# The last step of an attention stage, the lead-in of a GRU, and its 128 steps written out in a row

**Profile.** How to read it: one execution, slowest core, us unless ns; L and a number is a source line. 1 busy time by engine, 2 the same in 40 slices (tenths; PEclk the granted TensorE clock), 3 DMA queues, 4 the chain that set the end, 5 groups by cost and what they waited for, 6 DMA issues and landing times.

```text
span 1206.2 us, 43928 instructions
## 1 busy us (share of the span) xinstructions
PE 1132.3 (94%) x16184; PEld 784.0 (65%) x16184; DVE 865.0 (72%) x3117; ACT 759.7 (63%) x2467; POOL 618.6 (51%) x939
## 2 busy tenths in 40 slices
PE   6988979999999889999999997999999999999997
PEld 3447845555555468778888786777777764566665
DVE  5974688999999878888888885555555555765654
ACT  0136879999999845555555554666666666655453
POOL 6012567888888734566555654333333332355545
PEclk9997999999999989999999998999999999899999
DMA  7000000000000000000000000000000000000000
GB/s 241 1 1 1 3 1 1 0 0 0 0 0 0 1 2 3 0 0 0 0 0 0 0 1 2 2 0 0 0 0 0 0 1 1 0 11 14 14 17 19
DMA packets 10834, 10.26 MB, mean 9 GB/s; under 512 B 9232, under 2 KB 9872, under 8 KB 10640
## 3 DMA queue, kind: packets, MB, share of 16 engines
q1 hardware_dynamic: 10768, 9.35, 2.6%
HBM read 7.25 MB, written 2.10 MB: 8 GB/s over the span
## 4 chain that ended last, share of the span: by engine, by line
PE 65%; ACT 21%; DVE 6%; issue 4%; POOL 2%; DMA 0%; SPq 0%; ACTq 0%; POOLq 0%; DVEq 0%
ACT big L787 13%; PE bank L1497 8%; PE bank L1831 5%; PE bank L1154 5%; PE bank L1849 5%; PE bank L1492 5%; PE bank L1143 3%; PE bank L1480 3%; PE bank L159 3%; PE bank L1232 3%; PE bank L1164 3%; PE bank L1181 2%; PE bank L1610 2%; PE bank L1202 2%; PE bank L1222 2%
## 5 line engine op out<-in xcount | busy, mean ns | idle before, releaser
L787 ACT ACTIVATE big<-big 128x128 f32<-128x128 f32 x512 | 219.2, 662 | 0.5 <-DVE big L836 0.5
L787 ACT ACTIVATION_READ_ACCUMULATOR big<-big 128x1 f32 x512 | 185.5, 460 | 0.0
L620 POOL TENSOR_TENSOR big<-big 128x512 f32<-128x512 f32 x128 | 132.9, 1039 | 48.6 <-DVE big L825 48.4
L1057 POOL TENSOR_TENSOR big<-big 128x512 f32<-128x512 f32 x64 | 66.6, 1042 | 118.5 <-DVE big L1342 118.5
L1578 POOL TENSOR_TENSOR big<-g_a,g_b 64x64 f32 x128 | 40.1, 313 | 170.1 <-DVE g_a L1568 170.1
L836 DVE CUSTOM_DVE_ANT_0 big<-bank,cst 128x128 f32<-128x128 f32 x512 | 117.9, 287 | 2.4 <-issue 2.1
L1559 DVE TENSOR_TENSOR_SCAN g_t<-g_zero_r,bank 128x128 f32<-128x128 f32 x128 | 53.9, 421 | 85.3 <-ACT g_zero_r L1544 85.3
L738 PEld LDWEIGHTS bank<-cst,big 128*128 128x128 f32 x512 | 56.4, 142 | 68.5 <-POOL big L620 24.5
L1544 ACT ACTIVATE g_zero_r<-bank,g_bias 128x64 f32<-128x64 f32 x128 | 40.7, 318 | 88.4 <-PE bank L1497 88.3
L1892 ACT ACTIVATE big<-bank 128x512 f32<-128x512 f32 x128 | 66.0, 603 | 45.0 <-PE bank L1831 45.0
L1761 POOL TENSOR_TENSOR big<-big 128x512 f32<-128x512 f32 x48 | 60.9, 1269 | 63.3 <-DVE big L1968 60.6
(11 more groups left out here) (271 smaller groups left out, 3162.2 us busy)
## 6 DMA issues: line engine op xcount, KB each, us to landing
cst<-consts_dram SPq DMA_DIRECT2D x1, 3364.5 KB, 14.3
out_dram<-h SPq DMA_DIRECT2D x8, 256.0 KB, 2.6
big<-x_dram SPq DMA_DIRECT2D x3, 512.0 KB, 5.9
cst<-consts_dram SPq DMA_DIRECT2D x3, 256.0 KB
big<-x_dram SPq DMA_DIRECT2D x1, 513.0 KB, 4.1
big<-consts_dram SPq DMA_DIRECT2D x4, 96.0 KB, 2.2
cst<-consts_dram SPq DMA_DIRECT2D x4, 48.0 KB, 1.9
g_ih_exchanged<-consts_dram SPq DMA_DIRECT2D x2, 96.0 KB, 7.7
```

Source lines behind the costliest of these rows:

```text
L620: nc.gpsimd.tensor_tensor(P, P, a_rs[t % 4].unsqueeze(2).to_broadcast([128, 4, 128]), ALU.mult).then_inc(a_n_r, 1)
L787: m = nc.scalar.activation(P, P, ACT.Exp, bias=a_mx[tb % 4][:, k:k + 1], scale=-1.0, accum_out=a_sm[tb % 4][:, k:k + 1])
L1057: nc.gpsimd.tensor_tensor(w, w, f_rs[l][:, 8 * s:8 * s + 8].unsqueeze(2).to_broadcast([128, 8, 64]), ALU.mult).then_inc(f_w_r, 1)
```

**Starting point.**

- time, median of 3 (lowest to highest): 1210.65 us (1209.56 to 1212.6)
- the profiled execution: its time, its span: 1208.13 us, 1206.2 us
- TensorE matmul busy: 1132.3 us (94%)
- VectorE, ScalarE, GpSimd busy: 865.0, 759.7, 618.6 us
- 300 to 400 us (in stage 2): busy TensorE, VectorE, ScalarE, GpSimd: 96.43, 90.82, 100.00, 81.04 of 100 us
- 600 to 700 us (in stage 3): the same: 99.25, 83.33, 58.32, 59.39 of 100 us
- 800 to 900 us (in stage 5): the same: 95.80, 54.36, 61.19, 32.17 of 100 us
- granted TensorE clock, 300 to 400, 600 to 700, 700 to 800 us: 1.00, 1.00, 0.97 of full speed

**Computes.**

```python
h = _L0_tok_ref(x, ...)                           # stages 1a, 1b; h is (64, 128, 64)
h = h + _L0_attn_ref(_layernorm(h), ...)          # stage 2
h = h + _L0_ffn_ref(_layernorm(h), ...)           # stage 3
h = h + _L1_attn_ref(_layernorm(h), ...)          # stages 4, 5, 6
h = h + _L1_ffn_ref(_layernorm(h), ...)           # stage 7

# inside _L1_attn_ref: layer_norm -> xn, then twice (forward, and over reversed time)
def step(h, xt):
    gh = h @ w_hh.T + b_hh
    r = sigmoid(xt[:, :H] + gh[:, :H])
    z = sigmoid(xt[:, H:2 * H] + gh[:, H:2 * H])
    n = tanh(xt[:, 2 * H:] + r * gh[:, 2 * H:])
    h_new = (1.0 - z) * n + z * h
    return (h_new, h_new)
```

**Patch.**

- Stage 2: the copy of the transposed rows (`rows`, 128x128, from PSUM) goes from ScalarE to VectorE, once in every four slots.
- The centring of the expert weights (setup7) goes from stage 4 to the end of stage 2 and the beginning of stage 3, on other PSUM banks; one copy of stage 3's lead-in (`rowsT(0, 1, 2)`) is issued earlier in ScalarE's order.
- Stage 4: groups 0 and 1 (on TensorE and ScalarE) and group 0 (on VectorE) go into stage 3's last slots, and so do the recurrence's initial memsets and biases. From group 3 on, each group's transposes are followed by an unread product of 512 columns, the last group's by three.
- Stage 5: no loop; the 128 steps stand in a row on all four engines.

```diff
@@ stage2_act / stage2_dve
-            if u == 0 and exists(i, l, N2 - 1):
-                rows(i + l, 1 - l)                    # was in stage2_act.slot
+        def rows(i, l):                               # now in stage2_dve
+            v.wait_ge(a_t_r, i * 2 + (l + 1))
+            nc.vector.tensor_copy(xT[l], bank(2)[:, 0:128]).then_inc(a_xT_r, 1)
...
+            if u == 0 and exists(i, l, N2 - 1):
+                rows(i + l, 1 - l)
+            if isinstance(i, int) and i == N2 and t == 5:
+                setup7_dve(v, 1)
...
+            if isinstance(i, int) and i == N2 and t == 7:
+                setup7_dve(v, 0)
...
+            if isinstance(i, int) and i == N2 and t == 7:
+                setup7_dve(v, 2)
@@ stage2_pe, slot
+                if isinstance(i, int) and i == N2 and l:
+                    setup7_pe(pe, 1)
@@ stage2_act, slot
+            if isinstance(i, int) and i == N2 and t == 6:
+                stage3_act(act, start=2)
@@ stage3_pe, stage3_act, stage3_dve
+            if isinstance(i, int) and i == N2 and not l:
+                stage4_pe(pe, range(2))
...
             rows(0, 1, 2)
+            setup7_pe(pe, 0)
+            setup7_pe(pe, 2)
             pipelined3(pe, slot)
...
+            if isinstance(i, int) and i == N2:
+                stage4_act(act, range(l, l + 1))
...
+            if isinstance(i, int) and i == N2 - 1 and l:
+                gru_setup_dve(v)
+            if isinstance(i, int) and i == N2 and not l:
+                stage4_dve(v, range(1))
@@ stage4_pe
             m.then_inc(r_t, 1)
+            if g >= 3:
+
+                for k in range(3 if g == 7 else 1):
+                    gru_unread(0, 3, 512)
@@ stage 5
-    UN = 16
+    UN = L
...
-        with pe.Fori(0, L // UN - 1) as i:
-            steps(i, False)
-        steps(L // UN - 1, True)
+        steps(0)
...
-        with act.Fori(0, L // UN) as i:
+        for i in range(L // UN):                      # the same on VectorE and GpSimd
@@ main programs
-            stage4_dve(v, range(7))
-            setup7_dve(v)
-            stage4_dve(v, range(7, 8))
+            stage4_dve(v, range(1, 8))
...
-            pe.wait_ge(f_h_r, NP + 2)
-            stage4_pe(pe, range(4))
-            setup7_pe(pe, 0)
-            stage4_pe(pe, range(4, 7))
-            setup7_pe(pe, 1)
-            stage4_pe(pe, range(7, 8))
+            stage4_pe(pe, range(2, 8))
...
-            act.wait_ge(f_h_r, NP + 2)
-            stage4_act(act)
+            stage4_act(act, range(2, 8))
```

More of the change, by code:

```diff
@@ L1161, in weightsT @@
                 pe.wait_ge(f_ls_r, n - 1)
+            if half == 0 and not l and i_is(i, 0):
+                pe.wait_ge(m_setup, 6)
             for k in range(4):
@@ L1316, in stage3_act @@
             exp(0, 0, 1, 1)
+        elif start == 2:
+            rowsT(0, 1, 2)
         else:
-            rowsT(0, 1, 2)
             pipelined3(act, slot)
@@ L1434, in stage4_pe @@
             pe.wait_ge(r_dup, 9 + g)
+            if g < 2:
+                pe.wait_ge(f_ls_r, NP)
+            elif g == 3:
+                pe.wait_ge(f_h_r, NP + 2)
             if g >= 4:
@@ L1441, in stage4_pe, with stage4_act @@
             m.then_inc(r_t, 1)
-    def stage4_act(act):
+            if g >= 3:
+                for k in range(3 if g == 7 else 1):
+                    gru_unread(0, 3, 512)
+    def stage4_act(act, groups):
         act.wait_ge(r_lng, 1)
-        for g in range(8):
+        for g in groups:
             act.wait_ge(r_t, g + 1)
@@ L1501, in gru_pe, with steps @@
     def gru_pe(pe):
-        def steps(i, last):
+        def steps(i):
             for st in range(UN):
-                u, group, col = st % 2, st // GS, B * (st % GS)
+                u, group, col = st % 2, st // GS % 2, B * (st % GS)
                 n = i * UN + st
@@ L1516, in steps @@
                 gru_products(Z, 1, g_hs[1 - u], False).then_inc(g_zp, 1)
-                more = st % GS < 6 and not (last and group == 1)
+                done = st >= UN - GS
+                more = st % GS < 6 and not done
                 if more:
-                    gru_x(st % GS // 2, st % 2, 1 - group, i * UN + GS * (group + 1))
-                if last and group == 1:
+                    gru_x(st % GS // 2, st % 2, 1 - group, GS * (st // GS + 1))
+                if done:
                     gru_unread(0, 3, 384)
@@ L1533, in gru_pe @@
             gru_hn_bias(0, half)
-        with pe.Fori(0, L // UN - 1) as i:
-            steps(i, False)
-        steps(L // UN - 1, True)
+        steps(0)
     def gru_act(act):
-        with act.Fori(0, L // UN) as i:
+        for i in range(L // UN):
             for st in range(UN):
                 u, n = st % 2, i * UN + (st + 1)
-                group, col = st // GS, B * (st % GS)
+                group, col = st // GS % 2, B * (st % GS)
                 act.wait_ge(g_rp, n)
@@ L1549, in gru_act, with gru_setup_dve @@
                 nc.scalar.activation(g_n[u][:, :], g_t2[u].rearrange("p (n two) -> p n two", two=2)[:, :, 1], ACT.Tanh, bias=c("g_bih", 2, 3)).then_inc(g_nr, 1)
+    def gru_setup_dve(v):
+        for u in range(2):
+            nc.vector.memset(g_0r[u][:, :], 0.0).then_inc(g_setup, 1)
+            nc.vector.memset(g_hs[u][:, :], 0.0).then_inc(g_setup, 1)
+        nc.vector.memset(g_a[1][:, :], 0.0).then_inc(g_ar, 1)
+        nc.vector.memset(g_b[1][:, :], 0.0).then_inc(g_br, 1)
+        nc.vector.tensor_tensor(g_bias[:, :], c("g_bih"), c("g_bhh"), ALU.add).then_inc(g_setup, 1)
+        nc.vector.tensor_tensor(m_bg[:, :], c("m_bg"), c("m_bias"), ALU.add).then_inc(m_bg_r, 1)
+        v.wait_ge(g_setup, 5)
+        nc.vector.tensor_scalar(g_nbz[:, :], g_bias[:, 1:2], -1.0, None, ALU.mult).then_inc(g_hr, 1)
+        nc.vector.tensor_scalar(g_lng2[:, :], c("g_lng"), (1.0 + EPS) ** -0.5, None, ALU.mult).then_inc(r_lng, 1)
     def gru_dve(v):
-        with v.Fori(0, L // UN) as i:
+        for i in range(L // UN):
             for st in range(UN):
                 u, n = st % 2, i * UN + (st + 1)
-                group, col = st // GS, B * (st % GS)
+                group, col = st // GS % 2, B * (st % GS)
                 v.wait_ge(g_hp, n)
@@ L1572, in gru_pool @@
     def gru_pool(pool):
-        with pool.Fori(0, L // UN) as i:
+        for i in range(L // UN):
             for st in range(UN):
@@ L1716, in setup7_pe, with setup7_dve @@
         pe.wait_ge(m_loaded, LOADED7)
[L1717 to L1726, removed]
+        if k == 1:
+            pe.wait_ge(a_mx_r, NP * 4)
+        elif k == 0:
+            pe.wait_ge(a_pta_r, NP * 2)
+            pe.wait_ge(a_ptd_r, NP * 2)
+        else:
+            pe.wait_ge(a_oT_r, NP + 2)
+            nc.tensor.matmul(T(1, 2)[:, 0:16], c("centre"), c("m_g"), start=True, stop=True).then_inc(m_setup_ps, 1)
+            return
+        nc.tensor.matmul(T(1, k), c("centre"), c("m_w1", 512 * k, 512 * (k + 1)), start=True, stop=False)
+        nc.tensor.matmul(T(1, k), mean_of[:, :], c("m_bd", 512 * k, 512 * (k + 1)), start=False, stop=True).then_inc(m_setup_ps, 1)
+    def setup7_dve(v, k):
+        v.wait_ge(m_setup_ps, 3 if k == 2 else 2 - k)
+        if k == 2:
+            nc.vector.tensor_copy(c("m_g"), T(1, 2)[:, 0:16]).then_inc(m_setup, 1)
+        else:
+            nc.vector.tensor_copy(c("m_w1", 512 * k, 512 * (k + 1)), T(1, k)).then_inc(m_setup, 1)
     def hidden_bank(s, e):
```

**After the run.** Run time went down by 1.0%.

The changed kernel takes 1196.93 us (median of 4 runs, 1194.89 to 1199.2) against 1210.11 us of the kernel before beside it (1209.08 to 1212.6): 0.9896 of the time, 95% interval 0.9877 to 0.9916, or 13.2 us less. The profiled execution took 1199.2 us, one of the longer ones, and the profiled one of before 1208.13 us, one of the shorter ones; so the two traces differ by 8.8 us of span (1206.2 and 1197.4), and the rest lies in how executions of one kernel differ among themselves.

The account below looks back on a forecast made before the run. It took the recurrence's chain, ScalarE in stage 2 and VectorE's copies in stage 4 as limits; gains of 4.3, 4, 2.8 and 0.5 us summed to 11.6 us, hence 1199 us, 8 times in 10 between 1193 and 1206.

Parts of the forecast that it names:

- Seven table loads, 4.3 us: Recurrence: without the loop, seven inner boundaries each lose 0.61 us of table loading, 4.3 us less.
- The step that failed: Recurrence: without the loop ScalarE's activation table need be loaded only once, ahead of the first step; no cost was counted.
- The copy that leaves ScalarE, 4 us: Stage 2, paced by ScalarE: the copy holds it 0.16 us, 31 times; at most 5 us, counted as 4 us gain.
- VectorE's shorter chain in stage 4, 2.8 us: Stage 4: setup7, one copy and the recurrence's setup leave VectorE's chain, some 3.2 us; counted as 2.8 us gain.
- The caution about the last three unread products: Stage 4's end: these products may end a little after VectorE and take back part of the some 3.2 us.
- The handover, 0.5 us of either sign: Stage 2 to 3: setup7's work added, TensorE's first products freed from a wait; 0.5 us gain, either sign possible.
- The other side: Straight code starves four engines of instructions, 0.2 us in each of 128 steps; setup7 delays stage 3 by 3 us; some 1220 us; slower 0.07.

**Why the prediction was right, and what its sum lacked.**

The prediction was 1199 us, between 1193 and 1206; measured were 1196.93 us, 13.2 us less than before where the sum said 11.6. The main cause of the outcome is the work moved between stages 2, 3 and 4 together with the unread products: with the loop and ScalarE's copy put back, this part alone took 1203.31 us against 1210.61, 7.3 us less, and the sum had counted 3.3 us for it. The steps without a loop alone gave 3.6 us (1207.48 against 1211.1), the copy alone 1.7 us (1209.42 against 1211.1). That the sum came out within 1.6 us is partly luck: it counted about 2 us too much for the recurrence, and left out TensorE's granted clock, which by the estimate at the end of this section was worth some 3.6 us.

Two names for what follows: the handover is the stretch from stage 2's last exponential to the first update of h in stage 3, and the lead-in that from the recurrence's first product to its first sigmoid.

- **Seven table loads, 4.3 us: right, and half of the story.** With the loop alone taken away the recurrence went from 248.3 to 243.9 us, and no step over 1.93 us was left. The Trainium skill says in "ScalarE activation tables: per-element evaluation and per-set limits", section "Table sets in the compiler and the runtime", that table loads are placed per block, which would make it one per loop iteration; the traces agree, with 8 loads in the loop and one without. An iteration boundary cost only 0.61 us in all, since half of the load's 1.28 us was hidden behind TensorE's products. The Trainium skill gives, in "ScalarE: Activation LUTs", section "What ACT_TABLE_LOAD costs", 1283 ns for a load and some 1380 ns of drain beside it for every switch to another set; the load is 1283 ns here too, but no drain is to be seen: at an iteration boundary the sigmoid starts 1.29 us after the load's start.
- **The step that failed: one load, "ahead of the first step", at no cost.** Loaded once it was, but behind the wait for the first products: the lead-in grew from 4.3 to 5.7 us and took 1.4 us back. In the kernel before, the load had begun at 747.66 us, 6 us ahead of the first sigmoid, and so was hidden. With one more sigmoid ahead of the wait the lead-in was 4.3 us again.
- **The copy that leaves ScalarE, 4 us: right for the stage.** From the 65th of stage 2's 512 exponentials to the last it took 217.6 to 218.2 us in the three profiles with the copy on ScalarE and 213.6 to 214.3 us in the five with it on VectorE, 4.0 us less on the mean. ScalarE stayed at 200 busy of 200 us, so it still sets the pace there. The first 64 exponentials took 33.4 to 35.7 us whichever engine made the copy, and so one pair of profiles can show 3.0 us for the stage (252.3 to 249.3) and another 4.3 (252.3 to 248.0).
- **VectorE's shorter chain in stage 4, 2.8 us: 3.4 measured** (12.9 to 9.5 us). The caution about the last three unread products was not needed: they ended at 741.85 us, VectorE at 741.9. It was close, though: with setup7's products in the same queue TensorE ended the stage, which then took 12.3 us.
- **The handover, 0.5 us of either sign: too small, and for an incomplete reason.** It took 34.2 us in the profile of before, 36.6 us in two others that share its code there, and 33.0 to 33.2 us with the change. The reason given was a copy moved forward on ScalarE that frees TensorE's first products. With setup7 kept out of the handover, stage 3's second set of products did start 9.9 us after the last exponential instead of 11.4. But setup7's own products then take that place (11.9 us), and the granted clock, 1.00 in place of 0.50, gives most of the delay back: the handover took 32.6 us without setup7 in it, 33.0 with it.
- **What the sum lacked: TensorE's granted clock, in any term.** In the kernel before, TensorE has idle time at the handover and ahead of stage 4, and the clock goes to 0.50 there, the 1.2 GHz level (from 423.5 to 430.3 and from 734.1 to 740.9 us). Its profiled execution was a mild case: a handover of 34.2 us and a lead-in at 1.00. With the straight steps alone and with the copy alone, which leave the handover and stage 4 as before, the handover took 36.6 us both times, and the lead-in's first products ran at 0.55 and 0.64. The three profiled kernels with both the moves and the unread products had 1.00 in both places and 33.0 to 33.2 us. Without the unread products alone the lead-in took 7.2 instead of 5.7 us.
- **The other side, straight code that runs out of instructions (0.2 us in each step): not seen as forecast.** 125 of 127 steps took 1.91 to 1.93 us; two took 2.28 us, 0.7 us more in all.

How much the clock is worth can be estimated from the mean granted clock of each run. Between runs of one kernel on one chip (76 runs), a clock that is 0.001 lower goes with 0.67 us more. The moves with the unread products ran at 0.9837 on the mean (9 runs), the kernel before beside them at 0.9776 (12 runs), which makes some 4 of their 7.3 us the clock's and leaves some 3 for VectorE's chain, which shortened by 3.4 us. The copy alone ran at 0.9754 against 0.9777, which would take back 1.5 of its 4.0 us; 1.7 us were measured, with an interval from 0.1 to 3.3. For the whole change, at 0.983 in four runs, the parts are 4.0 us (copy), 3.4 (stage 4), 2.2 (recurrence and lead-in together, 252.6 to 250.4 us) and some 3.6 (clock), about 13 us in all. This is an estimate from a correlation; no run changes the clock alone.

Open: why the copy alone ran at a lower clock; and how the moves divide among themselves, since no run moves groups 0 and 1, the recurrence's setup or the one copy on ScalarE alone.

**What to carry to other kernels.**

Before a sum of stage times is trusted, look at the granted clock in the gaps between stages: work that TensorE must do anyway can be nearly free in such a gap (setup7's products delayed the next ones by 2.0 us, and the handover by 0.4), and products that nobody reads can hold the clock (1.5 us in the lead-in), but only as long as TensorE does not become what ends the stage (12.3 us in place of 9.5). Take a loop away where an engine loads a table at each iteration, and look where the one load that stays ends up: put a first use of it ahead of the wait. A profiled execution is one draw; where executions differ by several us, compare a stretch in several kernels that share its code.

**What was not expected of the hardware.**

- In the changed kernel two of the 127 steps take 2.28 us, the 41st and the 105th, 64 steps apart; they are the same two without the unread products and with the table load ahead. In the trace of the changed kernel VectorE's scan of the 41st step starts 0.77 us after the sigmoid's start instead of 0.42, with VectorE idle. With the straight steps alone, and with setup7 back in stage 4, no step does this. That VectorE waits for instructions is a guess. The trace does record reads of instructions: one of 8 KB starts 1.5 and 1.7 us after the first sigmoids of the two late steps. But with the straight steps alone such reads stand 1.7 us after the same two sigmoids, and no step is late; so the cause stays open.
- GpSimd's first addition of each step (64x64 elements, off the path) takes 355 ns on the mean in straight code, in the changed kernel and with the loop alone taken away, and 313 ns in the loop; the second takes 317, 316 and 317 ns.
